# Local attention core: four steps a group instead of nine

## The edit

In the local core two or three key blocks share a step: of the first half of the queries blocks 0, 1 and 2, 3; of the second half blocks 3, 4, 7 and 5, 6. Their exponentials stand side by side in one half of PR (512 or 384 columns), and all value products of a step are issued as one set. Score tiles whose part is 128 wide now hold four heads, in the local core and in the causal cores too; a local group has 15 tiles instead of 18. LAG, which places the maximum tiles, goes from 0.11 to 0.03 in the local core. The counts of matmuls and of columns are unchanged.

```diff
--- before.py
+++ after.py
@@ -84,9 +84,17 @@
                     mask = (q0 - lo, q1 - q0)
                 else:
                     mask = (0, P) if q0 == lo else None
-                mine.append([c, kb, q0, q1 - q0, mask])
-        for n, m in enumerate(mine):
-            steps.append((m[0], m[1], m[2], m[3], n == 0, n == len(mine) - 1, m[4]))
+                mine.append((kb, q0, q1 - q0, mask))
+        if local:
+            mine = [mine[0:2], mine[2:4]] if c == 0 else [mine[0:2] + mine[4:5], mine[2:4]]
+        else:
+            mine = [[m] for m in mine]
+        for n, parts in enumerate(mine):
+            placed, off = [], 0
+            for kb, q0, nq, mask in parts:
+                placed.append((kb, q0, nq, off, mask))
+                off += nq
+            steps.append((c, placed, off, n == 0, n == len(mine) - 1))
     maxes = []
     for qb in range(TPB):
         k0 = max(0, (qb - 1) * P) if local else 0
@@ -94,8 +102,8 @@
         per = 1 if nk > 512 else 2 if nk > 256 else 4
         for j in range(0, G, per):
             maxes.append((qb, tuple(range(j, j + per)), k0, nk))
-    tiles = [[(j,) if s[3] > 256 else (j, j + 1) for j in range(0, G, 1 if s[3] > 256 else 2)]
-             for s in steps]
+    tiles = [[(i, tuple(range(j, j + per))) for i, part in enumerate(s[1])
+              for per in [1 if part[2] > 256 else 2 if part[2] > P else 4] for j in range(0, G, per)] for s in steps]
     nt = sum(len(t) for t in tiles)
 
     def before(n):
@@ -109,12 +117,12 @@
 
     plan.second = min(n for n, m in enumerate(maxes) if m[0] >= TPB // 2)
     plan.ns, plan.nt, plan.nm = len(steps), nt, len(maxes)
-    plan.cleared = [] if local else [k for k, s in enumerate(steps) if s[6] is not None]
-
-    LAG = 0.11
+    plan.cleared = [] if local else [k for k, s in enumerate(steps) if s[1][0][4] is not None]
+
+    LAG = 0.03 if local else 0.11
     plan.alone = plan.second + (1 if local else 4)
     plan.chunk = sum(s[0] == 0 for s in steps)
-    cols = [s[3] for s in steps]
+    cols = [s[2] for s in steps]
     c0 = sum(cols[:plan.chunk - 1]) / sum(cols)
     weight = [m[3] * len(m[1]) for m in maxes]
 
@@ -143,7 +151,7 @@
             m = int((share - edge) / cols[k] * len(tiles[k]))
             plan.before_tile.setdefault((here, k, m), []).append((g, e))
 
-    plan.k_half = max(k for k, s in enumerate(steps) if s[0] == 0 or s[1] < TPB // 2)
+    plan.k_half = max(k for k, s in enumerate(steps) if s[0] == 0 or s[1][0][0] < TPB // 2)
     plan.nt_half = sum(len(t) for t in tiles[:plan.k_half + 1])
     return plan
 
@@ -423,7 +431,9 @@
             def score_tile(group, k, m):
 
                 par, base = group % 2, group * nt
-                c, kb, q0, nq, _, _, mask = plan.steps[k]
+                part, heads = plan.tiles[k][m]
+                c, parts = plan.steps[k][:2]
+                kb, q0, nq, _, mask = parts[part]
                 if k in plan.cleared:
                     mask = None
                 n = sum(len(t) for t in plan.tiles[:k]) + m
@@ -431,7 +441,7 @@
                     pe.wait_ge(s.rows[k > 0], (group + 1) * QUADS * 16)
                 bank = st[n % ST_RING]
                 pe.wait_ge(s.exp, base + plan.before(n) + 1 + ST_RING)
-                for u, j in enumerate(plan.tiles[k][m]):
+                for u, j in enumerate(heads):
                     at = u * nq
                     mm = nc.tensor.matmul(bank[:, at:at + nq], KA[par][:, j, kb * P:(kb + 1) * P],
                                           QA[par][:, c, j, q0 - c * CH:q0 - c * CH + nq], start=u == 0, stop=mask is None,
@@ -445,7 +455,7 @@
             def values(group, k):
 
                 par, ebase = group % 2, group * nt
-                c, kb, q0, nq, new, last, _ = plan.steps[k]
+                c, parts, _, new, last = plan.steps[k]
                 if new:
                     pe.wait_ge(s.evac, group * 2 + (c + 1))
                 if k in plan.cleared:
@@ -453,10 +463,12 @@
                 else:
                     pe.wait_ge(s.exp, ebase + sum(len(t) for t in plan.tiles[:k + 1]) + ST_RING)
                 half = (group * ns + k) % 2 * G
-                at = q0 - c * CH
-                for j in range(G):
-                    mm = nc.tensor.matmul(pv[j * VW:j * VW + HD + 1, at:at + nq], VALL[:, group * G + j, kb, :],
-                                          PR[:, half + j, 0:nq], start=new, stop=last, skip_group_check=True)
+                for n, (kb, q0, nq, off, _) in enumerate(parts):
+                    at = q0 - c * CH
+                    for j in range(G):
+                        mm = nc.tensor.matmul(pv[j * VW:j * VW + HD + 1, at:at + nq], VALL[:, group * G + j, kb, :],
+                                              PR[:, half + j, off:off + nq], start=new and n == 0,
+                                              stop=last and n == len(parts) - 1, skip_group_check=True)
                 mm.then_inc(s.pvstep, 1)
 
             LOADS = 6 * 16
@@ -757,14 +769,14 @@
             act.sem_inc(s.exp, ST_RING)
 
             def exps(group, k):
-                c, kb, q0, nq, _, _, _ = plan.steps[k]
                 first = sum(len(t) for t in plan.tiles[:k])
                 half = (group * ns + k) % 2 * G
                 act.wait_ge(s.pvstep, group * ns + k + 1)
-                for m, heads in enumerate(plan.tiles[k]):
+                for m, (part, heads) in enumerate(plan.tiles[k]):
                     n, nh = first + m, len(heads)
+                    _, _, nq, off, _ = plan.steps[k][1][part]
                     act.wait_ge(s.sfull, group * nt + n + 1)
-                    nc.scalar.activation(PR[:, half + heads[0]:half + heads[0] + nh, 0:nq],
+                    nc.scalar.activation(PR[:, half + heads[0]:half + heads[0] + nh, off:off + nq],
                                          st[n % ST_RING][:, 0:nh * nq].rearrange("p (h q) -> p h q", h=nh),
                                          ACT.Exp, scale=HSCALE).then_inc(s.exp, 1)
 
@@ -780,7 +792,7 @@
                         exps(group, k + 1)
                     elif group + 1 < GROUPS:
                         exps(group + 1, 0)
-                    if plan.steps[k][5]:
+                    if plan.steps[k][4]:
                         evac(group, k)
                     if group == GROUPS - 1:
                         early(k)
```

## The computation

```python
        k_gpos = starts[:, None] + jnp.arange(L)[None, :] - (w - 1)
        dist = q_pos[:, :, None] - k_gpos[:, None, :]
        allowed = (dist > 0) & (dist <= w) & (k_gpos[:, None, :] >= 0)
        scores = jnp.einsum('bhnqd,bhnkd->bhnqk', qb, kb) * scale
        scores = jnp.where(allowed, scores, NEG)
        attn = jax.nn.softmax(scores, axis=-1)
        attn = jnp.where(allowed.any(-1)[None, None, :, :, None], attn, 0.0)
        out = jnp.einsum('bhnqk,bhnkd->bhnqd', attn, vb)
...
    x = x + _L0_attn_a_ref(_layernorm(x, axis=-1), ...)
    x = x + _L0_ffn_ref(_layernorm(x, axis=-1), ...)
    x = x + _L0_attn_b_ref(_layernorm(x, axis=-1), ...)
    x = x + _L0_ffn_ref(_layernorm(x, axis=-1), ...)
```

## The kernel as it stood

| what | value |
|---|---|
| median of 3 runs | 1031.86 us (1029.41 to 1037.47) |
| the profiled execution: time, span | 1037.63 us, 1035.9 us |
| PE busy | 896.2 us, 87% |
| DVE busy | 695.0 us, 67% |
| ACT busy | 522.0 us, 50% |
| chain that ended last, by engine | PE 68%, DVE 21%, ACT 4% |
| local masks on scores (L440), first to last start | 105.2 to 262.0 us |
| exponentials (L767) | x784, 392.1 us |
| value products (L458) | x2112, 201.2 us |

### Its profile

The page is one execution under the profiler, slowest core; times in us unless marked ns, Lnnn a source line. Parts: engine busy times, 40 slices in busy tenths (PEclk is TensorE's granted clock), DMA queues, the critical chain, the costliest instruction groups (busy, mean ns, idle before and its releaser), DMA issues.

```text
span 1035.9 us, 17139 instructions
## 1 busy us (share of the span) xinstructions
PE 896.2 (87%) x6701; PEld 489.0 (47%) x6701; DVE 695.0 (67%) x1272; ACT 522.0 (50%) x1017; POOL 166.7 (16%) x216
## 2 busy tenths in 40 slices
PE   0898899999457799999999899486889999999988
PEld 0487566666343233433444467363233444333466
DVE  7974355555787577777777446838768777777352
ACT  1431355555131366777776654223257776676742
POOL 9500000000422011111111100022001111111110
PEclk9956799999776699999999999777689999999999
DMA  6330322220006131111110000005131111110001
GB/s 174 102 71 1 101 69 55 72 70 2 1 22 152 39 90 26 46 41 32 47 47 2 2 1 1 1 1 151 23 105 33 41 47 47 47 47 2 2 1 41
DMA packets 54592, 47.94 MB, mean 46 GB/s; under 512 B 13640, under 2 KB 48112, under 8 KB 54384
## 3 DMA queue, kind: packets, MB, share of 16 engines
q1 hardware_dynamic: 52640, 46.30, 17.0%
q10 hardware_dynamic: 1872, 0.55, 0.3%
HBM read 32.80 MB, written 13.63 MB: 45 GB/s over the span
## 4 chain that ended last, share of the span: by engine, by line
PE 68%; DVE 21%; ACT 4%; issue 3%; DMA 2%; SPq 1%; POOL 1%; DVEq 0%; ACTq 0%
PE pv_bank L458 15%; PE max_bank L408 15%; PE score_bank L436 14%; DVE neg_max L1046 7%; PE max_bank L412 5%; PE score_bank L440 3%; PE score_bank L646 2%; PE max_bank L638 2%; ACT probs L767 2%; DVE stats L972 2%; PE max_bank L494 1%; DVE normed L996 1%; DVE qk_split L1023 1%; SPq L1339 1%; PE max_bank L517 1%
## 5 line engine op out<-in xcount | busy, mean ns | idle before, releaser
L1046 DVE TENSOR_REDUCE neg_max<-max_bank 128x4 f32<-128x1024 f32 (+7 forms) x416 | 422.2, 1044 | 180.6 <-PE max_bank L412 179.2
L767 ACT ACTIVATE probs<-score_bank 128x512 f32<-128x512 f32 (+2 forms) x784 | 392.1, 555 | 260.5 <-PE score_bank L436 156.8
L436 PE MATMUL score_bank<-q_rows,k_rows 98*128 98x512 bf16 (+3 forms) x1056 | 267.3, 315 | 26.8 <-DMA q_rows<-neg_max_rows 19.9
L408 PE MATMUL max_bank<-k_rows,q_rows 96*128 96x256 bf16 (+3 forms) x1024 | 266.8, 328 | 14.5 <-DVE neg_max L1046 6.3
L458 PE MATMUL pv_bank<-probs,v_all 128*9 128x512 f32 (+3 forms) x2112 | 201.2, 453 | 3.6 <-POOL probs L1411 3.2
L436 PEld LDWEIGHTS score_bank<-q_rows,k_rows 98*128 98x128 bf16 x1056 | 93.0, 99 | 184.7 <-ACT probs L767 104.8
L1411 POOL TENSOR_SCALAR_AFFINE_SELECT probs<-probs 128x512 f32<-128x512 f32 x128 | 81.6, 637 | 459.7 <-ACT probs L767 459.4
L408 PEld LDWEIGHTS max_bank<-k_rows,q_rows 96*128 96x128 bf16 x1024 | 96.6, 101 | 98.7 <-DVE neg_max L1046 48.3
L412 PE MATMUL max_bank<-causal_n,ident_b 128*128 128x128 bf16 x512 | 110.7, 230 | 0.0
L412 PEld LDWEIGHTS max_bank<-causal_n,ident_b 128*128 128x128 bf16 x512 | 52.5, 102 | 39.0 <-issue 6.6
L440 PE MATMUL score_bank<-local_t,ident_b 128*128 128x256 bf16 (+1 forms) x288 | 62.8, 262 | 0.0
(11 more groups left out here) (255 smaller groups left out, 835.7 us busy)
## 6 DMA issues: line engine op xcount, KB each, us to landing
q_rows<-qk_parts SPq DMA_DIRECT2D x144, 96.0 KB
k_rows<-qk_parts SPq DMA_DIRECT2D x144, 96.0 KB
qk_parts<-qk_split SPq DMA_DIRECT2D x48, 256.0 KB, 3.5
q_rows<-neg_max_rows SPq DMA_DIRECT2D x192, 2.0 KB
b_qkv_w<-L_attn_b_w_qkv SPq DMA_DIRECT2D x1, 1536.0 KB, 10.4
x<-L_attn_a_x SPq DMA_DIRECT2D x2, 512.0 KB, 5.8
out<-x SPq DMA_DIRECT2D x4, 256.0 KB, 2.3
b_out_w<-L_attn_b_w_out SPq DMA_DIRECT2D x1, 512.0 KB, 11.6
```

Of the source, the lines that this page charges most:

```text
L408: mm = nc.tensor.matmul(bank[:, at + k:at + k + w], QA[par][0:MROW, qb // HQ, j, qb % HQ * P:(qb % HQ + 1) * P], KA[par][0:MROW, j, k0 + k ...
L436: mm = nc.tensor.matmul(bank[:, at:at + nq], KA[par][:, j, kb * P:(kb + 1) * P], QA[par][:, c, j, q0 - c * CH:q0 - c * CH + nq], start=u = ...
L767: nc.scalar.activation(PR[:, half + heads[0]:half + heads[0] + nh, 0:nq], st[n % ST_RING][:, 0:nh * nq].rearrange("p (h q) -> p h q", h=nh ...
L1046: v.tensor_reduce(nmax[:, heads[0]:heads[0] + nh, qb], src[:, :, 0:nk], AX.X, ALU.max, negate=True).then_inc(s.mfree, 1)
```

## Timing with the edit

Change in run time: +0.95%.

| | before | after |
|---|---|---|
| median | 1029.16 us (1026.41 to 1037.54, 14 runs) | 1040.78 us (1032.92 to 1046.73, 14 runs) |
| ratio, 95% interval | | 1.0095 [1.0065, 1.0126] |
| profiled execution: time, span | 1037.63, 1035.9 us | 1040.94, 1039.2 us |

The account below looks back on a forecast made before the run. TensorE's own stream was taken to bound the local core. Some 8 us saved on value sets, less about 1 us for the fill and 1 us for turns, gave net about 6.5 us off 1031.9: 1025.4 us, range 1018 to 1032.

Parts of the forecast that it names:

- Merged value sets save 8 to 8.8 us: Local core: nine value sets a group become four, each costing about 0.22 us whatever its width; 8.8 us at most.
- TensorE is full, so only its own stream counts: Middle of the local core: TensorE busy 50.00 of 50.00 us, so only its own stream moves the stage's end.
- strongest way to a slower end: Local core: TensorE waits for last exponential or next row maxima, some 2 us in eight groups, near 1040 us; slower: 0.08.
- Spreading the early turns over all four steps costs about 1 us: Last local group: two units of 0.26 + 0.29 us on DVE move behind the core, about 1 us given back.
- Nothing was put for the causal cores: Feed-forward cores: they change only in their 128-wide tiles, for which the forecast put nothing.
- About 1 us for the fill of the first step: Start of the local core: four tiles for three score banks make the fill wait on an exponential, about 1 us.

Follow-up runs that it names:

- all three mended: Changed kernel with row maxima issued ahead of the loads, early turns in two steps, and old two-head tiles in the causal cores: 1023.71 us, ratio 0.995 to the kernel before.
- the six kernels: Kernel before (ratio 1), changed (1.0095), before with causal tiles alone (1.005), changed with maxima ahead of loads (1.0024), turns in two steps (1.0037), or all three mended (0.995).

## Afterwards

### Why the prediction was wrong

The forecast was 1025 us, some 4 us less than the 1029.16 us that the kernel before took beside the changed one; measured were 1040.78 us, a ratio of 1.0095 [1.0065, 1.0126]. The main cause: three side effects, of 6.9, 5.2 and 5.2 us by the traces, outweigh a saving of 8 to 9 us that did come. They are work on VectorE that moved behind the local core, waits of TensorE for row maxima, and longer causal cores. All three follow from the change, none from the merged value products themselves; with all three mended the kernel took 1023.71 us, a ratio of 0.995 [0.9925, 0.9976].

- *Merged value sets save 8 to 8.8 us, since a set costs 0.22 us whatever its width.* Right. In the changed kernel a set of two or three key blocks takes 0.21 us per 128 columns plus some 0.23 us once. With the row maxima issued ahead of the loads, a group in the middle of the local core took 17.61 us, where it took 18.73 us with nine steps: 1.12 us a group, 9.0 us in eight. The whole core, from its first score tile to its end, took 147.9 us; with nine steps it took 156.0 us in a trace that began at much the same granted clock (0.82 and 0.80 up to the first read of the accumulator pv_bank): 8.1 us. It took 158.1 us in the trace of the kernel before, which began at 0.69. In the middle of this stage the granted clock was 1.00, the level of 2.4 GHz, in all of them. The Trainium skill, "TensorEngine Tiling (Array Packing)", section "Key Properties", says that changing the tiling mode drains the engine. The trace agrees as far as it goes, with some 0.23 us per turn to the narrow products and none between the blocks inside a set; that this cost is such a drain, no run shows.
- *TensorE is full, so only its own stream counts.* True of the kernel before (50.00 us busy of 50.00) and wrong for the kernel after (47.27 of 50.00). The change took the slack out of a chain that the forecast had not priced: row maxima through VectorE and SyncE's DMA issues back to the next group. The DMAs of the maxima stand behind six loads that wait for a score tile. That tile moved from 0.53 to 0.73 of a group's score columns, since the merged step of key blocks 3, 4, 7 counts by its first block, and the work left between these loads and the first score tile of the next group fell from 8.5 to 5.5 us. TensorE waited 0.6 to 1.6 us in each of six groups. Issuing the maxima ahead of the loads brought the local core from 153.1 to 147.9 us, and the ratio from 1.0095 to 1.0024. The forecast had named waits for the last exponential or for these row maxima as its strongest way to a slower end, about 2 us in each of eight groups and 1040 us in all. The kind was right, but at 5.2 us they are about a third of what was lost; that the end lies near 1040 us is luck, since it has two other causes as well.
- *Spreading the early turns over all four steps costs about 1 us.* The worst-sized term. An early turn brings a part of the first batch's output back to rows while the last group still runs. The cost was priced at the two turns that move (0.26 + 0.29 us each on VectorE), but the gating of the whole first batch waits for the last of them. Before, 5.2 us of this gating ran under the end of the core. After, it starts 1.7 us behind it: 12.94 us pass between the core's end and the next turn read, not 6.07. That is 6.9 us. With four turns behind each of the first two steps this fell to 7.43 us and the ratio from 1.0095 to 1.0037.
- *Nothing was put for the causal cores.* They cost 5 us. The new rule of four heads in a 128-wide score tile is not bound to the local core; alone in the kernel before it gave 1034.95 us, a ratio of 1.005 [1.0031, 1.0069], with 8.85 in place of 8.53 us between two reads of the accumulator. That this comes from a maximum tile which now stands ahead of the next group's first score tile was read from the order of the work, not tried.
- *About 1 us for the fill of the first step.* The trace after shows no such wait: the sixteen matmuls of the first step follow each other at 0.21 us, from 101.86 to 105.04 us, and the next work at 105.25. The granted clock was 0.50 there, the level of 1.2 GHz; how it would be at 1.00 no run shows.

The sum by the traces: -8.1 + 5.2 + 6.9 + 5.2 (2.5 and 2.7 us in the causal cores) = +9.2 us, against 9.8 us measured. The share of the maxima is the least sure, 5.2 us by the traces and 7 us or so by the ratios, whose intervals allow both. With all three mended 5 of the 8 us are left, and the trace says where the rest went: the core took 149.6 us, not 147.9, of which 1.1 us lie in the last group, where the turns now stand in two steps, and 7.43 us in place of 6.07 still lie behind it (156.0 - 149.6 - 1.4 = 5.0 us).

### What to carry to other kernels

When steps become longer, list everything that is counted in steps or tiles (here the tile that lets loads start, the work spread over "the first four steps", the slots for another engine's work) and recompute where in time each lands; the merged work itself was the easy part. A full engine tells what bounds the kernel before; what will bound it after is read from the slack of the chains that must keep up with it, here from issue to first use of the row maxima and from the last turn to the gating. And a rule in a shared planner acts on every caller, so each caller's rows have to be priced.

### What was not expected of the hardware

Up to the local core the six kernels do the same work, and yet the first score tile started between 96.3 and 105.2 us. The granted clock of the two ends differed on the way: 0.68, 0.50 and 0.67 in the stretches 50 to 60, 60 to 70 and 70 to 80 us of the kernel before, 0.80, 0.69 and 0.83 in those of the kernel with all three mended, with TensorE busy for 7.5 us or more of every 10 in both. One trace of each kernel cannot show whether this goes with the kernel or with the execution; the 14 runs of the changed kernel alone lie 13.8 us apart. Two single profiles can thus differ by 9 us ahead of anything that was changed, and stretches have to be compared from a common landmark.
